# Square-root and Silu tables in the front and tail of a macaron transformer block, norms by GpSimd powers

## The diff under test

ScalarE loads further table sets: square root behind the sines, the logarithm and exponential set within the front, Silu behind the last softmax exponential, square root again behind the last Silu. A magnitude is one Sqrt (scale 0.25 for the half), and Silu is one pass from PSUM. The reciprocal roots of x, of x1, of x2 and of two tiles of h are powers on GpSimd; EPS comes into the variance through a third, constant triple in the statistics. The clamp and one product leave VectorE, the gates leave GpSimd. The programs of all engines are re-ordered.

```diff
-POOL_NORMS, POOL_GATES, POOL_POWERS = 2, 2, 2
+POOL_NORMS, POOL_POWERS = 2, 2
+ACT_ROOTS = 2
+EPS_IN_VAR = (EPS, EPS * EPS / (1.0 + EPS), EPS, EPS)
-        st = sb("st", [P, 4, TILES, 6])
+        st = sb("st", [P, 4, TILES, 9])
 # GpSimd
+            def x_power(k):
+                pool.wait_ge(x_mv[0], k + 1)
...
+                g.tensor_tensor(rstd[:, 0, rows(k)], mv[:, 0, rows(k), 1], const_col[:, 1:1 + n], ALU.pow).then_inc(x_rstd[0], 1)
+            def yn_power(k):
+                pool.wait_ge(x1_mv, k + 1)
+                n = width(k) // P
+                g.tensor_tensor(rstd[:, 2, rows(k)], mv[:, 1, rows(k), 1], const_col[:, 1:1 + n], ALU.pow).then_inc(yn_rstd, 1)
+            def scaled_g1():
+                pool.wait_ge(qkv_in, 16)
+                g.tensor_scalar(g1_scaled[:], g1, (1.0 + EPS) ** -0.5, None, ALU.mult).then_inc(g1_ready, 1)
-            def gate(t):
-                pool.wait_ge(weighted_ready, t + 1)
-                pool.wait_ge(silu_s, t + 1)
-                g.tensor_tensor(gated[:, t], weighted[:, t], sig[:, t], ALU.mult).then_inc(gated_pool, 1)
+            def h_power(t):
+                pool.wait_ge(h_mv, t + 1)
+                g.tensor_tensor(rstd[:, 3, t:t + 1], mv[:, 2, t, 1:2], const_col[:, 1:2], ALU.pow).then_inc(h_root, 1)
+            def x2_power(t):
+                pool.wait_ge(x_mv[1], t + 1)
+                g.tensor_tensor(rstd[:, 4, t:t + 1], mv[:, 3, t, 1:2], const_col[:, 1:2], ALU.pow).then_inc(x_rstd[1], 1)
+            x_power(0)
+            x_power(1)
+            x_power(2)
+            corner_masks()
             power(1)
+            scaled_g1()
+            yn_power(0)
             power(2)
+            yn_power(1)
+            ones_columns()
+            yn_power(2)
             norm1(2)
 # ScalarE
+            def magnitude(k):
                 act.wait_ge(*((z_ready[0], 1) if k == 0 else (z_pool, k)))
                 m = mag[:, 0, rows(k)]
-                activation(m, m, ACT.Ln, bias=const_col[:, 1:2]).then_inc(ln_z[0], 1)
...
-                activation(m, m, ACT.Exp, scale=0.5).then_inc(mag_ready[0], 1)
+                activation(m, m, ACT.Sqrt, scale=0.25).then_inc(mag_ready[0], 1)
...
-            def sigmoid_exp(t):
-            def sigmoid_ln(t):
-            def sigmoid_out(t):
+            def silu(t):
+                act.wait_ge(up_mm, t + 1)
+                activation(up[:, t], CHAIN_BANK[t][:, 0:PADDED], ACT.Silu).then_inc(silu_out, 1)
 # ScalarE's program, the front as it is after
             turned_x(0)
+            turned_x(1)
             sines()
+            table("sqrt_and_others")
+            centred_weights()
             square()
             turned_x(2)
+            magnitude(0)
             square(1)
             square(2)
+            magnitude(1)
+            magnitude(2)
             normedT(0)
+            table("natural_log_exp_and_others")
             normedT(1)
+            y_ln(0)
+            y_ln(1)
             split_heads(0, 0)
...
 # and from the last softmax exponential on
             exp(4, 3)
+            table("silu_and_others")
+            silu(0)
             normed2T(1)
+            silu(1)
             attn_T(3)
             normed2T(2)
             normed2T(3)
+            silu(2)
             turned_x2(0)
+            silu(3)
+            table("sqrt_and_others")
             square_2(0)
             turned_x2(1)
+            mag2(0)
             turned_x2(2)
             square_2(1)
             turned_x2(3)
             square_2(2)
+            mag2(1)
             square_2(3)
+            mag2(2)
+            mag2(3)
 # VectorE
+            v.memset(st[:, :, :, 6:8], 0.0)
+            for i, c in enumerate(EPS_IN_VAR):
+                v.memset(st[:, i, :, 8:9], P * c)
-            def clamp_up(t):
-            def weight_up(t):
             def gate(t):
                 dve.wait_ge(gate_mm, t + 1)
-                dve.wait_ge(weighted_ready, t + 1)
-                dve.wait_ge(silu_s, t + 1)
-                v.tensor_tensor(gated[:, t], weighted[:, t], sig[:, t], ALU.mult).then_inc(gated_dve, 1)
+                dve.wait_ge(silu_out, t + 1)
+                v.tensor_tensor(gated[:, t], GATE_BANK[t][:, 0:PADDED], up[:, t], ALU.mult).then_inc(gated_ready, 1)
 # TensorE's program, the tail as it is after
             normed2T(3)
             turned_x2(0)
             project_down(1)
+            hidden(3)
             hidden_gate(3)
             spectral_2(0)
             turned_x2(1)
+            project_down(2)
+            project_down(3)
             turned_x2(2)
             spectral_2(1)
             turned_x2(3)
             spectral_2(2)
             spectral_2(3)
```

More of the change, by code:

```diff
@@ L169, in pair @@
             return sem(name + "_1"), sem(name + "_2")
[L171 to L173 removed]
+        x_stats, x_mv, x_rstd, xT_mm, xT_out, spec_mm, sq_out, z_ready, mag_ready, x_new = (
+            pair(n) for n in ("x_stats", "x_mv", "x_rstd", "xT_mm", "xT_out", "spec_mm",
+                              "sq_out", "z_ready", "mag_ready", "x_new"))
         z_pool, z_pool_2 = (sem(n) for n in ("z_pool", "z_pool_2"))
[L175 to L176 removed]
+        xc_mm, xc_out, x1_stats, x1_mv, g1_ready, yn_rstd, ln_y, y_rstd, yn_dve, yn_pool, y_ready, n1T_mm, n1T_out = (
+            sem(n) for n in ("xc_mm", "xc_out", "x1_stats", "x1_mv", "g1_ready", "yn_rstd", "ln_y", "y_rstd", "yn_dve",
                              "yn_pool", "y_ready", "n1T_mm", "n1T_out"))
@@ L256, in _, with corner_masks @@
             g.memset(first_mask[:], 0.0).then_inc(first_zeroed, 1)
[L258 to L269, removed]
+            def corner_masks():
+                pool.wait_ge(qkv_in, 16)
+                g.tensor_copy(corner[:], corner_raw).then_inc(corner_made, 1)
+                pool.wait_ge(first_zeroed, 1)
+                pool.wait_ge(corner_made, 1)
+                for j in (0, 2):
+                    at = FIRST_ENDS[j] - BQ * (j + 1)
+                    g.memset(first_mask[:, at - BQ:at], NEG)
+                for j, cs in ((0, 2 * BQ), (2, P)):
+                    at = FIRST_ENDS[j] - BQ
+                    dst = first_mask[:, at - (cs - BQ):at - (cs - BQ) + 2 * cs].rearrange("p (j c) -> p j c", c=cs)[:, :, cs - BQ:cs]
+                    ins = g.tensor_copy(dst, corner[:, 1:2, :].to_broadcast([P, 2, BQ]))
+                ins.then_inc(first_made, 1)
             def ones_columns():
@@ L319, in power_2 @@
                 g.tensor_tensor(mag[:, 1, t], sq[:, 1, t, 0:P], sq[:, 1, t, P:2 * P], ALU.add).then_inc(z_pool_2, 1)
+            x_power(0)
+            x_power(1)
+            x_power(2)
+            corner_masks()
             power(1)
+            scaled_g1()
+            yn_power(0)
             power(2)
+            yn_power(1)
+            ones_columns()
+            yn_power(2)
             norm1(2)
             rope_both()
+            residual_input(0)
+            residual_input(1)
             rope_one(0)
-            ones_columns()
+            residual_input(2)
             rope_one(1)
[L328 to L332, removed]
             residual_input(3)
             residual_sum(0)
+            norm2(0)
             residual_sum(1)
-            gate(0)
+            norm2(1)
+            h_power(2)
+            h_power(3)
+            x2_power(0)
+            x2_power(1)
             residual_sum(2)
             residual_sum(3)
-            gate(1)
             power_2(0)
             power_2(1)
+            x2_power(2)
+            x2_power(3)
         @block.scalar
@@ L349, in _, with table @@
             act.preload_act_table_set("trig_and_small")
[L351 to L359, removed]
+            def table(name):
+                act.preload_act_table_set(name)
             def turned_x(k):
@@ L368, in square @@
                            ACT.Square).then_inc(sq_out[0], 1)
-            def mag_ln(k):
+            def magnitude(k):
                 act.wait_ge(*((z_ready[0], 1) if k == 0 else (z_pool, k)))
                 m = mag[:, 0, rows(k)]
-                activation(m, m, ACT.Ln, bias=const_col[:, 1:2]).then_inc(ln_z[0], 1)
-            def mag_exp(k):
-                act.wait_ge(ln_z[0], k + 1)
-                m = mag[:, 0, rows(k)]
-                activation(m, m, ACT.Exp, scale=0.5).then_inc(mag_ready[0], 1)
[L380 to L390, removed]
+                activation(m, m, ACT.Sqrt, scale=0.25).then_inc(mag_ready[0], 1)
             def y_ln(k):
-                log_var(1, 1, rows(k), x1_mv, k + 1, ln_y)
+                act.wait_ge(x1_mv, k + 1)
+                if k == 0:
+                    act.wait_ge(consts_dve, 2)
+                activation(ln_var[:, 1, rows(k)], mv[:, 1, rows(k), 1], ACT.Ln, bias=const_col[:, 0:1]).then_inc(ln_y, 1)
             def y_exp(k):
-                root(1, rows(k), ln_y, k + 1, y_rstd)
+                act.wait_ge(ln_y, k + 1)
+                activation(rstd[:, 1, rows(k)], ln_var[:, 1, rows(k)], ACT.Exp, scale=-0.5).then_inc(y_rstd, 1)
```

(190 more changed lines are left out.)

125 lines of the change are left out of this document (30 added, 95 removed).

## The computation

```python
def spectral(x, theta, phi, theta_noise, phi_noise):       # half-weighted, in front and in the tail
    real = x @ cos(theta + theta_noise)
    imag = x @ sin(phi + phi_noise)
    return sqrt(real * real + imag * imag)

x = x + 0.5 * spectral(norm(x), ...)                       # norm: mean, variance + 1e-5
y = norm(x)
h = y + attention(norm(y) * g1 + b1)                       # 16 heads of 8, rope, causal window of 128 back
x = x + h + (silu(n2 @ w1) * (n2 @ w3)) @ w2               # n2 = norm(h) * g2 + b2, hidden 352
x = x + 0.5 * spectral(norm(x), ...)
```

## Baseline

| | us |
|---|---|
| median of 3 runs | 63.57 (63.32 to 63.75) |
| span of the profiled execution, slowest core | 61.9 |
| spans of the eight cores | 60.8 to 61.9 |
| TensorE matmul busy | 51.3 |
| VectorE busy | 46.9 |
| ScalarE busy | 44.7 |
| GpSimd busy | 17.4 |

### Its profile

The page is one execution under the profiler, slowest core; times in us unless marked ns, Lnnn a source line. Parts: engine busy times, 40 slices in busy tenths (PEclk is TensorE's granted clock), DMA queues, the critical chain, the costliest instruction groups (busy, mean ns, idle before and its releaser), DMA issues.

```text
span 61.9 us, 2451 instructions; the slowest of 8 cores (60.8 to 61.9 us)
## 1 busy us (share of the span) xinstructions
PE 51.3 (83%) x1018; PEld 37.3 (60%) x1018; DVE 46.9 (76%) x127; ACT 44.7 (72%) x134; POOL 17.4 (28%) x38
## 2 busy tenths in 40 slices
PE   0798869496999799999899899869999999999100
PEld 0233636175877586694579467669797989864000
DVE  1229318659799889979999999957989897886540
ACT  2503998999459999782993991329489799889930
POOL 5700042130292080630000590003921942023000
PEclk9999999999999999999999999999999999999985
DMA  0576979300000000000000000000000000000112
GB/s 0 98 234 109 175 215 369 138 0 0 16 0 0 0 0 16 0 0 11 0 0 0 11 0 11 0 0 11 0 0 11 0 11 0 0 0 0 42 58 69
DMA packets 1722, 2.48 MB, mean 40 GB/s; under 512 B 176, under 2 KB 1200, under 8 KB 1712
## 3 DMA queue, kind: packets, MB, share of 16 engines
q1 hardware_dynamic: 1568, 2.07, 12.6%
q10 hardware_dynamic: 144, 0.26, 1.6%
HBM read 2.07 MB, written 0.26 MB: 38 GB/s over the span
## 4 chain that ended last, share of the span: by engine, by line
PE 48%; ACT 22%; DVE 15%; DMA 6%; issue 4%; ACTq 0%; DVEq 0%
PE ps L1026 8%; PE ps L994 7%; PE ps L1005 7%; DVE nmax L718 6%; ACT mag L346 6%; DMA raw<-angles 6%; PE ps L1047 5%; PE ps L1055 4%; DVE prob_T L732 4%; PE ps L940 4%; PE ps L1061 4%; ACT sq L346 3%; ACT rstd L346 3%; ACT ln_var L346 2%; PE ps L953 2%
## 5 line engine op out<-in xcount | busy, mean ns | idle before, releaser
L346 ACT ACTIVATE prob<-ps 128x480 f32<-128x480 f32 (+1 forms) x20 | 11.0, 552 | 3.0 <-PE ps L1005 2.7
L718 DVE TENSOR_REDUCE nmax<-ps 128x3 fp32r<-128x480 f32 (+2 forms) x24 | 11.6, 547 | 0.6 <-PE ps L994 0.5
L1005 PE MATMUL ps<-nmax,ident_r 128*128 128x480 f32 (+2 forms) x24 | 9.1, 414 | 0.5
L732 DVE STREAM_TRANSPOSE prob_T<-prob 128x960 f32<-128x960 f32 x7 | 8.2, 1175 | 0.7 <-ACT prob L346 0.6
L1026 PE MATMUL ps<-v_heads,prob_T 128*32 128x36 f32 x560 | 7.6, 202 | 0.7 <-issue 0.7
L1026 PEld LDWEIGHTS ps<-v_heads,prob_T 128*32 128x32 f32 x560 | 6.3, 110 | 2.5 <-issue 2.0
L890 PE MATMUL ps<-ident_b 128*128 128x512 bf16 x14 | 5.9, 505 | 1.9 <-POOL ident_b L250 1.9
L346 ACT ACTIVATE ln_var<-mv,const_col 128x1 f32<-128x1 f32 (+1 forms) x17 | 4.9, 290 | 1.9 <-DVE mv L639 1.9
L994 PE MATMUL ps<-rope,q_heads 32*128 32x160 f32 (+4 forms) x128 | 5.6, 304 | 0.4 <-ACT q_heads L346 0.3
L1005 PEld LDWEIGHTS ps<-nmax,ident_r 128*128 128x128 f32 x24 | 4.1, 188 | 2.8 <-DVE nmax L718 2.0
L940 PE MATMUL ps<-n1T,qkv_sb 128*128 128x128 f32 (+1 forms) x24 | 4.6, 327 | 1.2 <-ACT n1T L346 1.2
(11 more groups left out here) (100 smaller groups left out, 110.0 us busy)
## 6 DMA issues: line engine op xcount, KB each, us to landing
late_sb<-late SPq DMA_DIRECT2D x1, 640.0 KB, 7.2
cos_sin<-tables SPq DMA_DIRECT2D x1, 512.0 KB, 6.1
qkv_sb<-qkv SPq DMA_DIRECT2D x1, 358.0 KB, 3.8
raw<-angles ACTq DMA_DIRECT2D x1, 256.0 KB, 3.5
out<-x SPq DMA_DIRECT2D x4, 64.0 KB, 1.6
xt<-x SPq DMA_DIRECT2D x2, 64.0 KB, 3.3
xt<-x SPq DMA_DIRECT2D x1, 128.0 KB, 3.6
```

The lines of the kernel that those rows point to most:

```text
L346: return nc.scalar.activation(*a, **k)
L718: ins = v.tensor_reduce(nmax[:, g, i, m:m + n], src, AX, ALU.max, negate=True)
L732: v.transpose(prob_T[:, i:i + 2, at:at + n], prob[:, i:i + 2, 0:n]).then_inc(turned, 2)
L1005: ins = mm(dst, ident_r[:, :], nmax[:, g, i, m:m + n].unsqueeze(2).to_broadcast([P, n, cs]), start=False, stop=True, skip_group_check=True)
```

## On the chip

Run time went up by 2.7%.

The changed kernel takes 65.16 us (median of 5 runs, 64.70 to 66.45) where the kernel before takes 63.32 us (63.04 to 63.75). The ratio is 1.027, with a 95% interval of 1.021 to 1.033: it is slower. The profiled execution took 64.70 us; its slowest core has a span of 62.5 us [before: 61.9 us].

The account below looks back on a forecast made before the run. It took ScalarE to set the pace in front and tail, TensorE from 44.00 to 54.30 us. Sum: 63.6 - 1.2 (front) - 1.5 (tail), middle about 0, = 60.9 us, between 59.2 and 62.9 us.

Parts of the forecast that it names:

- Front, a gain of 1.2 us: 5.80 to 14.60 us: some 3.9 us of ScalarE work go; chain to the second transposed norm gains about 1.2 us.
- The powers: Front, on GpSimd inside the chain statistics, root, norm: no row prices a power; estimated at 0.2 to 0.6 us.
- Middle, 0: 44.00 to 54.30 us, where TensorE sets the pace: its dense work is the same, merely re-ordered, about 0.
- Tail, a gain of 1.5 us: Tail, ScalarE-paced: one-pass Silu gains some 0.4 us; nine or so logarithms and exponentials leave ScalarE; 1.5 us in all.
- Table loads in the open: Rival: three added loads (3.8 us) exposed and GpSimd's powers late outweigh 2.7 us gains: 64.5 us; slower by over 1%, 0.07.

## Review

### Why the prediction was wrong

The forecast was 60.9 us, faster by 2.7 us; measured were 65.16 us against 63.32 us, slower by 1.8 us.

**Main cause.** TensorE's clock fell. The re-ordering took two mask matmuls of attention, which in the kernel before ran in TensorE's waits in the front, out of them. It then idled for 1.6 us ahead of the first transposed norm and 0.55 us ahead of the first projection, and the granted clock went from 2.4 to 1.2 GHz on all eight cores, for long enough that their mean clock was 0.945 to 0.973 (0.981 to 1.000 before). Eight projections took 2.08 us in place of 1.16 us. With eight filler matmuls (result unused) in those two waits and nothing else changed, the clock stayed at full speed in the front and the kernel took 63.27 us: 1.89 us less, the whole loss. TensorE's order alone does not make the fall: the kernel before with nothing but TensorE's calls up to the first scores in the new order took 65.45 us, but with a wait of 1.5 us for ScalarE in another place and the clock at full speed in the front. The Trainium skill, in "TensorE: Matmul & The Clock Gate", Part 1, describes a gate that passes half or all of the clock pulses according to how busy the engine has recently been; the two levels and the fall behind an idle stretch agree with this trace.

**The step that failed.** The forecast put the new order of TensorE's matmuls at nothing: of the middle it says "TensorE's dense work is the same, merely re-ordered: about 0", and for the front it has no TensorE term at all and reckons along ScalarE at full clock. It looked at which engine was busiest there (ScalarE, 8.42 of 8.80 us) and not at what stood in TensorE's waits. In the changed kernel the waits that this order left empty cost 1.89 us of time by the fallen clock, and at full clock the order cost about another 1 us in the front (below). In TensorE's new order two masks left the places just ahead of and behind the first transposed norm, and a faster ScalarE was meant to bring the next work sooner. It did not come sooner: the first norm was ready at 11.29 us, before at 11.23 us (slowest cores). It ran beside an addition on GpSimd and took 0.75 us, where it took 0.35 us before.

**Front, a gain of 1.2 us.** The forecast had ScalarE reach its second transposed norm 1.2 us earlier, since some 3.9 us of its work left. Wrong also at full clock. With the waits filled it gets there at 14.5 us, 0.65 us later than in the kernel before (13.9 us, medians of the cores), and the first row maximum comes at 18.3 us in place of 16.6 us. That 1.65 us has three parts:

- 0.5 us: a later first new x. In the kernel with the waits filled, on six of the eight cores ScalarE's next step behind its square-root table load waits 0.1 to 0.8 us for a product of the spectral weights, which TensorE computes only behind fillers and the transposes of later tiles. Dealing out those first calls as in the kernel before took that wait away but delayed the sines, and the time stayed at 63.26 us.
- 0.1 us: from the first new x to the second transposed norm. The powers were sized rightly (0.55 us against an estimate of 0.2 to 0.6 us), but that is no less than the logarithm and exponential that they replace (0.29 and 0.20 us). In GpSimd's program the first power for x1 also stands behind an addition and a scaling and starts at least 0.3 us after its variance is there, so that the first norm starts 1.0 us or more behind its variance in place of 0.64 us. So the chain from statistics to norm got no shorter; the work that left ScalarE was largely not what the front waited for.
- 1.0 us: from the second transposed norm to the first row maximum. TensorE does three masks and the value projections ahead of the second tile's projections. The kernel before with TensorE's new order alone shows it too: 8.4 us from the first new x to the first row maximum in place of 7.5 us, at full clock. Putting the value projections back behind the scores was no remedy: with the waits filled this stretch got only 0.35 us shorter, because the projections then waited 0.8 us for VectorE, and the attention loop got 1.2 us longer.

**Middle, 0.** Between first and last row maximum it takes 0.9 us less (22.2 against 23.15 us), with and without the fillers. What of the change brings it was not tested.

**Tail, a gain of 1.5 us.** Right in direction: from the last row maximum to the last output sum it takes 17.6 us in place of 18.8 us, 1.2 us less. There Silu is one pass of 0.49 us and the magnitude one of 0.31 us; how the gain divides was not tested.

**Table loads in the open**, the rival at 64.5 us. Not what happened, although the time came out on its side. With all three added loads in it the kernel matched the one before once the clock was kept up. The late powers that this rival also names did occur (0.3 us and more on the first norm), but from the first new x to the second transposed norm it took only 0.1 us longer. The Trainium skill, "ScalarE: Activation LUTs", section "What ACT_TABLE_LOAD costs", gives about 1283 ns for every set, which this trace repeats, and a further 1380 ns of draining at a switch, which it does not: the activation behind the load at 5.91 us starts at 7.20 us, 0.01 us after its end.

**A term outside the span.** Time minus the slowest core's span is nearly constant: 1.74 to 1.83 us with the program of before, 2.08 to 2.20 us with the changed one. This 0.37 us is outside the profile's span. It about equals what the kernel with the waits filled gains inside it (61.1 against 61.45 us, medians of the slowest spans), so that the two kernels tie. Two more table sets in the kernel before left its constant at 1.8 us; where the 0.37 us comes from was not found.

In sum: 1.84 us slower is about 1.8 us of clock in the span and 0.37 us outside it, less 0.35 us of gain inside it. The 2.1 us that middle and tail bring are mostly eaten by 1.65 us in the front that are not the clock's.

### What to carry to other kernels

Filler and small independent matmuls in TensorE's waits are part of the kernel's timing: when calls are moved, look for the longest stretch that the new order leaves TensorE idle in, and at the granted clock behind it, before counting any other gain. Moving a short root from ScalarE to GpSimd frees ScalarE but does not shorten the chain through it, here 0.55 us against 0.29 plus 0.20 us. A stage's busiest engine isn't proof that relieving it moves the end of that stage.

### What the runs showed of the hardware

- The granted clock fell to half on all eight cores around two idle stretches of TensorE, 1.6 us and 0.55 us with one transpose between them. On the three cores with the longest fall it was down by 11.6 us, ahead of the second stretch; on the other five it fell at 12.5 to 14.8 us, within the second stretch or up to 1.1 us behind it; idle stretches of up to 0.7 us between 9 and 15 us in the kernel before left it at full speed on all eight. A stretch of 1.5 us in the run of the kernel before with TensorE's new front did not make it fall on any core in the front, so one idle length alone does not tell.
- The fall lasted differently on cores of one execution (some 6.8 us on three cores, with a mean clock of 0.945, and some 3.4 us on five, with 0.96 to 0.97), and the stretch from the first new x to the first row maximum followed it: 11.0 us against 9.9 to 10.0 us, and 8.6 us without a fall.
- The difference between time and slowest span was the same within 0.12 us over all runs of a program, but 0.37 us larger for the changed program.
- Some VectorE instructions were slower beside GpSimd. The first norm of after (second line) took 0.75 us beside GpSimd's addition (first line):

```profile
10.47 0.73 POOL L282 TENSOR_TENSOR mag<-sq 128x256 f32<-128x256 f32 x1
10.54 0.75 DVE L652 TENSOR_SCALAR yn<-x,mv,rstd 128x128 f32<-128x128 f32 x1
```

  In the run with the waits filled and TensorE's first fillers dealt out as in the kernel before (core 5) the addition was over at 12.04 us and the same norm took 0.34 us; now the new x of the second tile, which stands beside the addition, is the slow one, with 0.65 us:

```profile
11.32 0.72 POOL L282 TENSOR_TENSOR mag<-sq 128x256 f32<-128x256 f32 x1
11.54 0.65 DVE L638 SCALAR_TENSOR_TENSOR x<-mag,rstd,xt 128x128 f32<-128x128 f32 x1 [0.90 <-ACT mag L381]
...
12.11 0.34 DVE L652 TENSOR_SCALAR yn<-x,mv,rstd 128x128 f32<-128x128 f32 x1
```

  The two change places on all eight cores: in the changed kernel the norm takes 0.74 or 0.75 us and that new x 0.35 us; in the other run the norm takes 0.33 or 0.34 us and the new x 0.65 to 0.82 us. So it goes with the overlap and not with the instruction. In the kernel before neither overlaps the addition, and both take 0.35 us. How much of the 0.4 us reaches the end of the kernel was not tested; in both runs the first norm ends 2.6 to 2.7 us behind the first new x (3.0 us on one core of the changed kernel).
- A GpSimd power of one column per partition takes 0.55 us, of two columns 0.70 us.
